# Masking each weight tile on two engines, and splitting the last tile too

### Which function is being tuned?

```python
x = x + matmul(fake_quant(layernorm(x)), fake_quant(ctx))                   # stage 1
block_on = mask.reshape(64, 32, 64, 32).astype(float32).sum((1, 3)) > 0
x = x + einsum("bsk,nk->bsn", layernorm(x), weight * block_on_elements)     # stage 2
x = x + (silu(x3 @ gate.T) * (x3 @ up.T)) @ down.T                          # stage 3, x3 = layernorm(x)
```

### What does the change do?

The last tile is split too. Its parts go into place 0, and those of tile 14 into a new, third place. VectorE multiplies the lower half of each tile by the flags, GpSimd the upper half; the flags have two places. VectorE now makes the flags and the lower half of tile k + 1 before it subtracts tile k. The subtraction of tile 15 comes after `t1(0)`, a sum of stage 3's weights. TensorE takes batch 0's rows of tiles 13, 14 and 15 first, then batch 1's.

```diff
@@ -32,7 +32,7 @@
...
 LATE = 1
-SPLIT = range(2, KT - 1)
+SPLIT = range(2, KT)
 CHUNKS = FT // 4
@@ -72,6 +72,10 @@
...
         with ExitStack() as scope:
+            scope.enter_context(nc.sbuf_tensor("w_third_gap", [P, CONV, D], F16))
+            w_hi_third, w_lo_third = (scope.enter_context(nc.sbuf_tensor(name, [P, D], F32R))
+                                    for name in ("w_hi_third", "w_lo_third"))
+        with ExitStack() as scope:
             xc = scope.enter_context(nc.sbuf_tensor("xc", [P, 7, KH, 2, P], F16))
@@ -96,7 +100,7 @@
...
         blk_on_t = sb("blk_on_t", [P, 2, BLK], F32)
-        blk_on = sb("blk_on", [P, NBLK], F32)
+        blk_on = sb("blk_on", [P, 2, NBLK], F32)
         stats = sb("stats", [P, B, NB * 6], F32)
@@ -127,6 +131,13 @@
...
         hid = [hid_a, hid_b, hid_c, hid_d]
+        def high_of(k):
+
+            return w_hi_third[:, :] if k == KT - 2 else w_hi[:, 0 if k == KT - 1 else k % 2, :]
+
+        def low_of(k):
+            return w_lo_third[:, :] if k == KT - 2 else w_lo[:, 0 if k == KT - 1 else k % 2, :]
+
         def col(n):
@@ -177,7 +188,8 @@
...
         mask_step = sem("mask_step")
-        weight_ready = sem("weight_ready")
+        lower_masked = sem("lower_masked")
+        upper_masked = sem("upper_masked")
         w_hi_ready = sem("w_hi_ready")
@@ -376,12 +388,35 @@
...
                                    ).then_inc(w_in[n % 2][x], 16)
+            def mask_upper(k, lo, hi):
+
+                w = raw[:, 2 * (k % 4) + 1, :].rearrange("p (n c) -> p n c", c=BLK)[:, lo:hi, :]
+                on = blk_on[:, k % 2, lo:hi].unsqueeze(2).to_broadcast([P, hi - lo, BLK])
+                nc.gpsimd.tensor_tensor(w, w, on, ALU.mult).then_inc(upper_masked, 1)
+
+            def upper_tile(k):
+                pool.wait_ge(mask_step, 2 * k + 2)
+                if k < KT - 1:
+                    pool.wait_ge(raw_in[2 * (k % 4) + 1], 16 * (1 + CTX_TILES // RAW + k // 4))
+                else:
+                    pool.wait_ge(last_half_in, 16)
+                if k == 0:
+                    for j in range(NB // 2, NB):
+                        mask_upper(0, j * BANK // BLK, (j + 1) * BANK // BLK)
+                else:
+                    mask_upper(k, NBLK // 2, NBLK)
+
+            for k in range(KT - 3):
+                upper_tile(k)
             pool.wait_ge(mask_read, 13)
             load_quad(0, B11)
+            upper_tile(KT - 3)
             pool.wait_ge(mask_read, 14)
             load_quad(0, B12)
+            upper_tile(KT - 2)
             pool.wait_ge(w_lo_ready, 2 * (12 - SPLIT.start + 1))
             load_quad(0, B21)
+            upper_tile(KT - 1)
             pool.wait_ge(w_lo_ready, 2 * (13 - SPLIT.start + 1))
@@ -517,9 +552,9 @@
...
                 if k in SPLIT:
-                    for xs, ws in ((xt_hi, w_hi), (xt_lo, w_hi), (xt_hi, w_lo)):
-                        last = nc.tensor.matmul(out, xs[:, k - SPLIT.start, rows], ws[:, k % 2, cols],
-                                                start=False, stop=False)
+                    for n, (xs, ws) in enumerate(((xt_hi, high_of(k)), (xt_lo, high_of(k)), (xt_hi, low_of(k)))):
+                        last = nc.tensor.matmul(out, xs[:, k - SPLIT.start, rows], ws[:, cols],
+                                                start=False, stop=k == KT - 1 and n == 2)
                     return last
@@ -529,7 +564,7 @@
...
                 else:
-                    pe.wait_ge(weight_ready, NB + 2 * k - 1 + h)
+                    pe.wait_ge(lower_masked if h == 0 else upper_masked, 2 + k)
             def stage2_row_tile(k, b):
@@ -543,7 +578,7 @@
...
             for j in range(NB):
-                pe.wait_ge(weight_ready, j + 1)
+                pe.wait_ge(lower_masked if j < NB // 2 else upper_masked, j % 2 + 1)
                 stage2_bank(0, 0, j)
@@ -554,15 +589,15 @@
...
             stage2_row_tile(1, 1).then_inc(weight_used, 1)
-            for k in range(2, KT - 2):
+            for k in range(2, KT - 3):
                 for b in range(B):
...
                 last.then_inc(weight_used, 1)
-            stage2_row_tile(KT - 2, 0)
-            stage2_row_tile(KT - 1, 0)
+            for k in range(KT - 3, KT):
+                stage2_row_tile(k, 0)
             for j in range(NB):
-                for k in (KT - 2, KT - 1):
+                for k in range(KT - 3, KT):
                     last = stage2_bank(k, 1, j)
@@ -833,7 +868,7 @@
...
                     half = slice(h * D // 2, (h + 1) * D // 2)
-                    act.wait_ge(weight_ready, k * 2 + (NB - 1 + h))
+                    act.wait_ge(lower_masked if h == 0 else upper_masked, k + 2)
                     if h == 0 and not first:
@@ -849,9 +884,18 @@
...
                     weights_high(i * 4 + m, m, False)
-            for k in range(KT - 4, KT - 1):
+            for k in range(KT - 4, KT - 2):
                 mask_sum(k + 1, (k + 1) // 4, (k + 1) % 4)
                 weights_high(k, k % 4, False)
+            mask_sum(KT - 1, KT // 4 - 1, 3)
+            for k in range(KT - 2, KT):
+                if k == KT - 1:
+                    act.wait_ge(weight_used, KT - 3)
+                for h in range(2):
+                    half = slice(h * D // 2, (h + 1) * D // 2)
+                    act.wait_ge(lower_masked if h == 0 else upper_masked, k + 2)
+                    nc.scalar.activation(high_of(k)[:, half], raw[:, 2 * (k % 4) + 1, half],
+                                         ACT.Copy).then_inc(w_hi_ready, 1)
             for j in range(NB):
@@ -1182,39 +1226,26 @@
...
             context(*range(27, CTX_TILES))
-            def blocks_on(k):
+            def blocks_on(k, m, shared=True):
                 dve.wait_ge(mask_read, k + 1)
...
                 dve.wait_ge(mask_step, k * 2 + 1)
-                vec.transpose(blk_on[:, :], blk_on_t[:, :, :].rearrange("p c n -> p (c n)")).then_inc(mask_step, 1)
+                if shared:
+                    dve.wait_ge(upper_masked, k)
+                vec.transpose(blk_on[:, m % 2, :], blk_on_t[:, :, :].rearrange("p c n -> p (c n)")).then_inc(mask_step, 1)
                 dve.wait_ge(mask_step, k * 2 + 2)
-            def mask_weights(s, lo, hi):
-
-                w = raw[:, s, :].rearrange("p (n c) -> p n c", c=BLK)[:, lo:hi, :]
-                on = blk_on[:, lo:hi].unsqueeze(2).to_broadcast([P, hi - lo, BLK])
-                vec.tensor_tensor(w, w, on, ALU.mult).then_inc(weight_ready, 1)
-
-            def mask_weights_0(*banks):
-
-                dve.wait_ge(raw_in[1], 16 * (1 + CTX_TILES // RAW))
-                for j in banks:
-                    mask_weights(1, j * BANK // BLK, (j + 1) * BANK // BLK)
-
-            def masked_tile(k, round, m, in_halves=False):
-
-                blocks_on(k)
+            def mask_lower(m, lo, hi):
+                w = raw[:, 2 * m + 1, :].rearrange("p (n c) -> p n c", c=BLK)[:, lo:hi, :]
+                on = blk_on[:, m % 2, lo:hi].unsqueeze(2).to_broadcast([P, hi - lo, BLK])
+                vec.tensor_tensor(w, w, on, ALU.mult).then_inc(lower_masked, 1)
+
+            def lower_tile(k, round, m, shared=True):
+                blocks_on(k, m, shared)
                 dve.wait_ge(raw_in[2 * m + 1], round * 16 + 16 * (1 + CTX_TILES // RAW))
-                mask_weights(2 * m + 1, 0, NBLK // 2)
-                if in_halves:
-                    dve.wait_ge(last_half_in, 16)
-                mask_weights(2 * m + 1, NBLK // 2, NBLK)
-
-            def split_tile(k, round, m):
-                masked_tile(k, round, m)
-                low_tile(k, m)
+                mask_lower(m, 0, NBLK // 2)
             def low_tile(k, m):
@@ -1231,27 +1262,40 @@
-            blocks_on(0)
-            mask_weights_0(0, 1, 2, 3)
+            blocks_on(0, 0, False)
+            dve.wait_ge(raw_in[1], 16 * (1 + CTX_TILES // RAW))
+            for j in range(NB // 2):
+                mask_lower(0, j * BANK // BLK, (j + 1) * BANK // BLK)
             for j in range(NB):
...
             normalise_half(3, 1, s12, copied=x1_copied[1])
-            masked_tile(1, 0, 1)
-            masked_tile(2, 0, 2)
+            lower_tile(1, 0, 1, False)
+            lower_tile(2, 0, 2)
             x_low(0, SPLIT.start, 8)
             low_tile(2, 2)
-            split_tile(3, 0, 3)
+            lower_tile(3, 0, 3)
+            low_tile(3, 3)
             x_low(1, 8, SPLIT.stop)
+            lower_tile(4, 1, 0)
             with dve.Fori(1, KT // 4 - 1) as i:
                 for m in range(4):
-                    split_tile(i * 4 + m, i, m)
-            for k in range(KT - 4, KT - 1):
-                split_tile(k, k // 4, k % 4)
-            masked_tile(KT - 1, KT // 4 - 1, 3, in_halves=True)
-
+                    lower_tile(i * 4 + (m + 1), i + (m + 1) // 4, (m + 1) % 4)
+                    low_tile(i * 4 + m, m)
+            def last_low(k):
+                for h in range(2):
+                    half = slice(h * D // 2, (h + 1) * D // 2)
```

(10 more changed lines are left out.)

### What did one profiled run look like?

The page is one execution under the profiler, slowest core; times in us unless marked ns, Lnnn a source line. Parts: engine busy times, 40 slices in busy tenths (PEclk is TensorE's granted clock), DMA queues, the critical chain, the costliest instruction groups (busy, mean ns, idle before and its releaser), DMA issues.

```text
span 715.0 us, 11583 instructions
## 1 busy us (share of the span) xinstructions
PE 687.2 (96%) x4714; PEld 497.9 (70%) x4714; DVE 554.3 (78%) x644; ACT 297.2 (42%) x409; POOL 114.9 (16%) x177
## 2 busy tenths in 40 slices
PE   1899899999999999999999999999999999999998
PEld 1344446788688888888888888888885444444544
DVE  5997788999899977677777767776789898595247
ACT  4999987878434433323332333233355132100000
POOL 0000000004004212311321132122010111121200
PEclk9999999999999999999999999999999999999999
DMA  9999999999919999999999999998872989999971
GB/s 365 414 420 421 423 421 390 423 421 299 211 31 194 210 211 211 166 168 192 160 165 174 198 159 163 172 195 145 154 152 44 184 163 181 217 181 236 174 152 60
DMA packets 49963, 161.23 MB, mean 225 GB/s; under 512 B 4216, under 2 KB 4472, under 8 KB 41464
## 3 DMA queue, kind: packets, MB, share of 16 engines
q0 software_dynamic: 38528, 88.09, 67.9%
q1 hardware_dynamic: 11376, 72.41, 24.7%
q10 hardware_dynamic: 8, 0.00, 0.0%
HBM read 246.47 MB, written 2.10 MB: 348 GB/s over the span
## 4 chain that ended last, share of the span: by engine, by line
PE 77%; DMA 7%; DVE 7%; ACT 5%; issue 2%; POOL 0%; DVEq 0%; ACTq 0%; SPq 0%
PE bank L578 44%; PE bank L659 22%; PE bank L521 8%; ACT q L763 3%; DMA raw<-in_mask_t 2%; DMA raw<-in_ctx 2%; DMA ring_odd<-in_up 2%; PE bank L675 1%; ACT raw L810 1%; DVE conv L1096 1%; DVE raw L1198 1%; PE bank L450 1%; PE bank L524 1%; DVE stats L1008 1%; DMA X<-in_x 1%
## 5 line engine op out<-in xcount | busy, mean ns | idle before, releaser
L578 PE MATMUL bank<-xc,ring 128*128 128x256 f16 x2016 | 222.5, 273 | 0.9 <-DVE quad L1327 0.9
L578 PEld LDWEIGHTS bank<-xc,ring 128*128 128x128 f16 x2016 | 197.2, 98 | 24.4 <-issue 1.7
L578 PE MATMUL bank<-xc,ring_odd 128*128 128x256 f16 x1024 | 113.9, 273 | 0.0
L578 PEld LDWEIGHTS bank<-xc,ring_odd 128*128 128x128 f16 x1024 | 100.1, 98 | 11.7
L763 ACT ACTIVATE q<-raw,small 128x2048 uint8<-128x2048 f32 x32 | 65.7, 2089 | 2.9 <-DMA raw<-in_ctx 2.7
L457 PE MATMUL bank<-conv,xt 128*128 128x512 f16 x256 | 59.4, 386 | 7.6 <-DVE conv L1096 5.8
L414 POOL DMA_DIRECT2D ring<-in_down x56 | 30.8, 552 | 162.5 <-PE bank L659 134.9
L375 POOL DMA_DIRECT2D ring<-in_gate x28 | 20.4, 727 | 219.5 <-ACT raw L810 108.9
L457 PEld LDWEIGHTS bank<-conv,xt 128*128 128x128 f16 (+1 forms) x256 | 24.9, 99 | 41.9 <-issue 11.7
L1096 DVE TENSOR_SCALAR conv<-q,small 128x2048 f16<-128x2048 uint8 x32 | 40.5, 1283 | 11.3 <-ACT q L763 10.8
L659 PE MATMUL bank<-ring,hid_c 128*128 128x512 f16 x208 | 46.2, 379 | 0.0
(11 more groups left out here) (160 smaller groups left out, 959.8 us busy)
## 6 DMA issues: line engine op xcount, KB each, us to landing
raw<-in_ctx SPq DMA_DIRECT2D x32, 1024.0 KB, 17.4
ring<-in_down POOLq DMA_DIRECT2D x56, 512.0 KB, 7.8
raw<-in_mask_t SPq DMA_DIRECT2D x16, 1024.0 KB, 11.8
raw<-in_w_t SPq DMA_DIRECT2D x15, 1024.0 KB, 10.2
ring<-in_gate POOLq DMA_DIRECT2D x28, 512.0 KB, 11.2
ring<-in_up POOLq DMA_DIRECT2D x28, 512.0 KB, 14.1
ring_odd<-in_gate POOLq DMA_DIRECT2D x26, 512.0 KB, 11.1
ring_odd<-in_up POOLq DMA_DIRECT2D x26, 512.0 KB, 13.0
```

The lines of the kernel that those rows point to most:

```text
L578: last = nc.tensor.matmul(to[:, g * 2 * P:(g + 1) * 2 * P], w_block(n, x, p)[:, g, k, :], xc[:, c, k, :, :].rearrange("p h r -> p (h r)"), ...
```

### What were the times without the change?

| what | before |
|---|---|
| device time, median of 3 | 716.63 us (716.34 to 717.52) |
| profiled execution | 716.85 us, span 715.0 us |
| TensorE busy | 687.2 us, 96% of the span |
| VectorE busy | 554.3 us, 78% |
| ScalarE busy | 297.2 us, 42% |
| GpSimd busy | 114.9 us, 16% |

### Did it help?

Slower: a run takes 1.5% more time than it did.

The changed kernel takes 727.50 us (727.25 to 728.24, five runs) against 716.79 us (716.34 to 717.77, five runs) for the kernel before on the same chip: 1.0148 times the time, 95% interval 1.0136 to 1.0159. The profiled execution took 727.5 us with a span of 725.7 us, 10.7 us more than the 715.0 us of before.

What follows compares the result with a forecast made beforehand. TensorE sets the end between 127 and 188 us, VectorE only just ahead; with turns, tiles exceed TensorE's time. 4 to 9 us plus about 1 us, less 1.9 us gained, leaves some 5.5 us: 722 us, range 713.7 to 728.

Steps and rivals of the forecast that it cites:

- Taking turns: In the tile loop, GpSimd and VectorE can't both read two operands at once; a tile takes 5.84 to 6.26 us.
- the steady stretch: Between 127 and 188 us, each tile takes 0.37 to 0.79 us above TensorE's 5.47; over eleven tiles 4 to 9 us.
- the end: Last tile holds up batch 0's rows, about 1 us lost; split matmuls save 1.4 us, hidden normalisation perhaps 0.5 us.
- The rival, masks that overlap freely: GpSimd's masks overlap VectorE's work, VectorE drops to 3.96 us a tile, TensorE never waits: 714.3 us; chance of faster 0.35.

### Why was the prediction right in direction and too small in size?

**The main cause.** GpSimd's masks and VectorE's two-operand instructions took turns. Each mask stopped VectorE for 1.72 us to save it 1.22 us, and three such hold-ups came together ahead of tile 4, where TensorE had no finished tile in hand. With GpSimd writing unused elements for 1.81 us in place of masking, and orders and signals unchanged, the kernel took 718.4 us in place of 727.5 us; with all masks back on VectorE and the rest of the change kept, 721.8 us.

**Taking turns: right.** The prediction rested on it, before any trace of this kernel showed it. The Trainium skill, "SBUF — State Buffer" (Who interferes with whom), says that a VectorE instruction with two SBUF inputs contends with a GpSimd instruction that reads SBUF and not with one that only writes. The traces agree on both halves: VectorE's halves took 2.94 us against a mask and a mean of 1.22 us against a memset.

**The failed step: the cost was put on the steady stretch alone, as the excess of a tile over TensorE's 5.47 us, 0.37 to 0.79 us, times eleven tiles, 4 to 9 us; the first of these tiles had no term.** What the runs showed in its place: 7.8 of the 11.7 us of loss sit at tile 4, 5.4 us of added wait and 2.35 us of slow clock behind it. The diff puts the flags and the lower mask of tile 5 ahead of tile 4's subtraction just where TensorE has no tile in hand, and the wait there was 5.75 us, against 0.34 us before. With GpSimd only writing, in the same order, it was 1.0 us: tile 4's subtraction started at 125.99 us in place of 130.59 us. Of these 4.60 us, 1.72 us come from hold-ups ahead of tile 4's own mask (122.55 against 124.27 us), 1.17 us from the flags of tile 5 (0.74 against 1.91 us) and 1.71 us from its mask (1.22 against 2.93 us). With all masks on VectorE, where both masks of tile 5 stand ahead, the wait was 3.4 us. The prediction read the steady stretch only and did not follow the new order through the first tile.

**The steady stretch: there, but too large in the sum.** A mask was put at 2.3 us, a tile at 5.84 to 6.26 us. A mask that nothing held up took 1.92 us, a tile 5.64 us, 5.67 us on average over ten tiles. TensorE wants one every 5.44 us (24 matmuls 0.227 us apart), so ten tiles come 2.3 us short. Between tile 4 and tile 14 TensorE never waited, as its slow matmuls had given VectorE 2.35 us; but it wanted tile 14 2.7 us earlier than before (batch 1's rows of tile 13 come behind it now), and there it waited 2.49 us. No kernel without GpSimd's masks had a wait at tile 14.

**Missed: the clock.** After the wait at tile 4 the granted clock was 0.53 for 5 us, mostly the 1.2 GHz level, and eleven matmuls took 2.35 us more than at the full one.

**Mis-sized: the end.** About 1 us was put down for the last tile and 1.9 us counted as gained, 1.4 us of it for less work of TensorE on the split last tile and 0.5 us for work on batch 0 that runs beside batch 1's matmuls. Waits at tiles 14 and 15 were 2.49 and 1.40 us, and the gain was 1.36 us. Without GpSimd's masks, and with VectorE's old order of work, these parts of the change still lost: 722.2 us with batch 0's rows of tiles 13 to 15 first, 718.4 us with those of tiles 14 and 15 alone first, as before the change, against 716.8 us for the kernel before. Putting the rows first asks for tile 15 2.7 us earlier (twelve matmuls of 0.227 us) of an engine that has no slack. TensorE's saving on the split tile was real, but VectorE pays for it with two more halves (2.35 us) just where TensorE waits for VectorE: 1.6 us even with the old order of rows.

**The sum.** Forecast 722 us, measured 727.5 us: a loss of 5.4 us was forecast and one of 10.7 us came. The steady stretch was put at 4 to 9 us where it led to one wait of 2.49 us, and the start, 7.8 us, at nothing; that the total still came within 5.5 us is luck, as these errors partly cancel. The rival, masks that overlap freely, was put at 714.3 us; the kernel in which GpSimd only writes holds up no VectorE half and took 718.4 us. So even with a free second engine this change gains nothing: waits of 1.0 us at tile 4 and 1.8 us at tile 15 use up the saving. In the profiled execution of that kernel stage 3's matmuls come 0.6 us later than before and the span is 1.8 us longer; what lengthens stage 3 was not found.

Not tried: the offload with VectorE's old order at tile 4 alone. With the old order at every tile, the wait at tile 4 was 2.3 us, but VectorE then stood idle for ScalarE, a tile took 6.29 us and the kernel 735.0 us.

### What carries over to other kernels?

An offload from VectorE to GpSimd is only one if the two instructions can run side by side, which float32 masks and subtractions with two SBUF operands did not do here: compare the time that the GpSimd instruction stops VectorE (1.7 us here) with what VectorE is spared (1.2 us), not with zero. Where a producer is only just fast enough, read the first and the last tile by themselves: an instruction moved ahead of the one that TensorE waits for delays it by its full length there, and asking for the last tile earlier bought a wait (3.8 us of time with all masks on VectorE). Work saved on TensorE by more work on VectorE gained nothing here where TensorE waits for VectorE.

### What did the runs show of the hardware?

- The record of a held-up instruction contains the time it stood: 2.94 us for a VectorE half of 1.22 us, 2.95 us for a GpSimd mask of 1.92 us. Where records on both engines grow at once (VectorE's busy time by 17.8 us over twelve tiles here), part of the busy time is standing and not work.
- The flags' small TENSOR_SCALAR (128x64, 0.19 us) was held as well: 1.91 us behind a mask and 0.74 us behind a memset, though it has one tensor operand and the memset reads nothing (each seen once at that length, just ahead of tile 4). The Trainium skill, "SBUF — State Buffer" (Who interferes with whom), says that VectorE in a 2-port mode contends with GpSimd and that `tensor_scalar` can enter one, which would fit.
- GpSimd's multiply of 1,024 float32 elements per partition took 1.92 us unhindered. The Trainium skill, "GPSIMD Engine Reference" (Elementwise — side-by-side cycle accounting), gives 4,497 ns for an add of 2,048 elements; half of that, an estimate, is 2.25 us. The trace is somewhat faster.
- How long TensorE stands does not alone tell whether its clock falls. In the profiled executions the granted clock stayed at 1.00 behind the waits of 1.6 and 1.8 us and fell behind those of 3.4, 4.2 and 5.8 us. It also fell behind one of 2.2 us (all masks on VectorE, tile 15's subtraction ahead of the sum of stage 3's weights) and one of 2.7 us (masks on GpSimd, subtraction first, tile 14), but stayed at 1.00 behind one of 2.3 us there (tile 4) and behind the one of 2.49 us at tile 14 of the changed kernel. What tells these apart was not found.
